# Time mix and channel mix of a decoder layer in one block, with other ways to take maxima in attention and in the quantised feed-forward part

## What was changed

Time mix and channel mix stand in one block, `mixes_pass`. The last two steps of time mix carry the normalisation, transposes, affine, mixing and splitting of channel mix's first group; the last group's output projection and residual stand inside the first group of channel mix. The norm factors of channel mix are computed in two halves on GpSimd (the first from groups 0 to 3), the root as a logarithm and an exponential on ScalarE; the weights are split by ScalarE (high) and GpSimd (low). In attention one instruction per tile adds the output and takes the maximum of the rows, and statistics and minimum stand behind later reductions of scores. The maximum over the partitions is a transpose on TensorE of the column read as 128 columns, and a reduction on VectorE. In the output pass the first group is rounded in pieces of 1, 1, 2 and 4 channel blocks, each just ahead of its use. The diff, cut:

```diff
-def time_mix_pass(nc, shared, dram):
...
+def mixes_pass(nc, shared, dram):
...
+        def first_of_channel(g):
+            return isinstance(g, int) and g == 0
+        def wait_mixed_key(eng, g, c):
+            if first_of_channel(g):
+                eng.wait_ge(cs["mixed"], c + 1)
+            else:
+                wait(eng, cs["mixed"], g, 2 * CC, 2 * c)
         with nc.Block() as block:
             @block.sync
             def _(sp):
                 sp.wait_ge(shared["k_stored"], 16 * PIECES * PARTS)
...
+                wait(sp, s["r"], G - 1, CC, CC - 1)
+                sp.dma_start(raw_v[:], dram["fWv"].rearrange("(k p) n -> p k n", p=P)).then_inc(cs["wv_in"], 16)
...
+                pool.wait_ge(shared["k_stored"], 16 * PIECES * PARTS)
+                pool.memset(c_xn[:, :, :, 0:1], 0.0).then_inc(s["zeros"], 1)
+                def low_weights(n, raw, parts):
+                    pool.wait_ge(cs["w_hi"], n)
+                    pool.tensor_tensor(parts[1][:], raw, parts[0][:].bitcast(F32), ALU.subtract).then_inc(cs["w_lo"], 1)
+                def factors(part):
+                    a, z = FACTORS_OF[part]
+                    msum, var, vpe, t, rstd, shift = (small[:, i, a:z] for i in (0, 1, 2, 3, 7, 8))
+                    done = part * FACTOR_STEPS
+                    def link(ins):
+                        nonlocal done
+                        done += 1
+                        ins.then_inc(cs["factor"], 1)
+                        pool.wait_ge(cs["factor"], done)
+                    pool.wait_ge(s["stats"], z)
+                    link(pool.tensor_tensor(msum, stats[:, a:z, 1], stats[:, a:z, 4], ALU.add))
+                    link(pool.tensor_tensor(t, stats[:, a:z, 1], stats[:, a:z, 4], ALU.subtract))
+                    link(pool.tensor_tensor(var, stats[:, a:z, 2], stats[:, a:z, 5], ALU.add))
+                    link(pool.tensor_tensor(t, t, t, ALU.mult))
+                    link(pool.tensor_scalar(t, t, 0.25, None, ALU.mult))
+                    link(pool.tensor_scalar(var, var, 1.0 / C, None, ALU.mult))
+                    link(pool.tensor_tensor(var, var, t, ALU.add))
+                    link(pool.tensor_scalar(vpe, var, EPS, None, ALU.add))
+                    pool.wait_ge(cs["root"], 2 * part + 2)
+                    link(pool.tensor_tensor(t, rstd, rstd, ALU.mult))
+                    link(pool.tensor_tensor(t, t, vpe, ALU.mult))
+                    link(pool.tensor_scalar(t, t, -0.5, 1.5, ALU.mult, ALU.add))
+                    link(pool.tensor_tensor(rstd, rstd, t, ALU.mult))
+                    link(pool.tensor_tensor(shift, msum, rstd, ALU.mult))
+                    link(pool.tensor_scalar(shift, shift, -0.5, None, ALU.mult))
+                def difference(g):
+                    for c in range(CC):
+                        wait(pool, cs["xn"], g, CC, c)
+                        wait(pool, cs["mixed"], g, 2 * CC, 2 * CC - 1, back=1)
+                        pool.tensor_tensor(pair(diff, c), c_xn[:, c, :, 1:T + 1], c_xn[:, c, :, 0:T], ALU.subtract).then_inc(cs["diff"], 1)
+                def step(g):
+                    for half in range(2):
+                        pool.tensor_tensor(two(xs, g, half), two(xs, g, half), two(x1s, g, half), ALU.add).then_inc(cs["sum"], 1)
+                    if within(g + 1):
+                        difference(g + 1)
+                low_weights(1, raw_k[:], w_k)
+                factors(0)
+                pool.wait_ge(s["zeros"], 10)
+                difference(0)
+                wait(pool, s["den_s"], G - 1)
+                low_weights(2, raw_v[:], w_v)
+                factors(1)
+                groups(pool, step, 1)
...
                 def step(g, i):
                     if within(g + 1):
                         affine(g + 1, 1 - i)
+                    else:
+                        channel_affine(0)
...
                     if within(g + 2):
                         normalise(g + 2)
+                    elif g + 2 == G:
+                        act.wait_ge(cs["factor"], FACTOR_STEPS)
+                        wait(act, s["transposed"], G - 1, CC, CC - 1)
+                        channel_normalise(0)
+                    else:
+                        mixed_parts(0)
...
                     wait(act, s["arg_gate"], g)
                     act.activation(gate[:], gate[:], ACT.Exp, bias=GATE_LOG, scale=-1.0).then_inc(s["gate"], 1)
+                    if g == G - 1:
+                        channel_normalise(1)
...
+                def root(part):
+                    a, z = FACTORS_OF[part]
+                    act.wait_ge(cs["factor"], part * FACTOR_STEPS + 8)
+                    act.activation(small[:, 4, a:z], small[:, 2, a:z], ACT.Ln).then_inc(cs["root"], 1)
+                    act.wait_ge(cs["root"], 2 * part + 1)
+                    act.activation(small[:, 7, a:z], small[:, 4, a:z], ACT.Exp, scale=-0.5).then_inc(cs["root"], 1)
+                def high_weights(raw, parts, came):
+                    act.wait_ge(cs[came], 16)
+                    act.activation(parts[0][:], raw, ACT.Copy).then_inc(cs["w_hi"], 1)
...
+                def mixed_parts(g):
+                    for c in range(CC):
+                        wait_mixed_key(act, g, c)
+                        if c == 0:
+                            wait(act, cs["hid"], g, HC, HC - 1, back=1)
+                        act.activation(k_parts[0][:, c, :], xk[:, c, :], ACT.Copy).then_inc(cs["k_hi"], 1)
...
+                            wait(act, cs["hid"], g, HC, k)
+                            if first_of_channel(g) and k == 0:
+                                wait(act, s["num"], G - 1)
...
+                        act.activation(gated[:, half, :], ps_r[:, half, :], ACT.Tanh, scale=0.5).then_inc(cs["th"], 1)
+                    if first_of_channel(g):
+                        root(1)
+                    if within(g + 1):
+                        channel_affine(g + 1)
+                        mixed_parts(g + 1)
+                    if within(g + 2):
+                        if isinstance(g, int) and g == 0:
+                            act.wait_ge(cs["factor"], 2 * FACTOR_STEPS)
+                        channel_normalise(g + 2)
                 for j in range(GT):
                     normalised(0, j)
@@ -532,6 +726,12 @@
                 normalise(1)
                 for g in range(G):
                     step(g, g % 2)
+                    if g == 1:
+                        high_weights(raw_k[:], w_k, "wk_in")
+                    if g == G - 4:
+                        root(0)
+                high_weights(raw_v[:], w_v, "wv_in")
+                groups(act, channel_step, 2)
...
+                def new_values(g):
+                    wait(dve, s["new"], g, CC + 1, CC)
                     wait(dve, s["v"], g, CC, CC - 1)
                     dve.tensor_tensor(at(ev), at(e_new), sequences(ps_v), ALU.mult).then_inc(s["ev"], 1)
+                def denominator(g):
                     wait(dve, s["old"], g)
                     dve.tensor_tensor_scan(whole(den_s), whole(e_old), whole(e_new), 0.0, ALU.mult, ALU.add).then_inc(s["den_s"], 1)
+                def sums(g):
...
                         weighted_mean(g - 1)
                     if within(g + 1):
                         low_part(g + 1, 1 - i)
+                    new_values(g)
+                    if not within(g + 1):
+                        mix(0, xk, F_TMK)
+                    denominator(g)
+                    if not within(g + 1):
+                        low_mixed(0)
                     sums(g)
                     if within(g - 1):
...
+                def mix(g, buf, factor):
+                    for c in range(CC):
+                        wait(dve, cs["diff"], g, CC, c)
+                        dve.scalar_tensor_tensor(pair(buf, c), pair(diff, c), col(factor, c), c_xn[:, c, :, 0:T],
+                                                 ALU.mult, ALU.add).then_inc(cs["mixed"], 1)
+                def low_mixed(g):
+                    for c in range(CC):
+                        wait(dve, cs["k_hi"], g, CC, c)
+                        wait_mixed_key(dve, g, c)
+                        dve.tensor_tensor(k_parts[1][:, c, :], xk[:, c, :], k_parts[0][:, c, :].bitcast(F32),
+                                          ALU.subtract).then_inc(cs["k_lo"], 1)
...
+                        if k > 0:
+                            wait(dve, cs["hi"], g, HC, k - 1)
+                            wait(dve, cs["square"], g, HC, k - 1)
+                            dve.tensor_tensor(squares[1][:, k - 1, :], square[:, (k - 1) % 4, :],
+                                              squares[0][:, k - 1, :].bitcast(F32), ALU.subtract).then_inc(cs["lo"], 1)
+                        if first_of_channel(g) and k == 2:
+                            mix(0, xr, F_TMR)
+                        if first_of_channel(g) and k == 5:
+                            residual(G - 1)
+                    if within(g + 1):
```

(124 more changed lines are left out.)

389 lines of the change are left out of this document (134 added, 255 removed).

## The computation

```python
# RWKV layer on y = layernorm(x)
xn = layernorm(y, ln1_g, ln1_b); xx = time_shift(xn)
k = (xn * tmk + xx * (1 - tmk)) @ Wk.T
v = (xn * tmv + xx * (1 - tmv)) @ Wv.T
sr = sigmoid((xn * tmr + xx * (1 - tmr)) @ Wr.T)
x1 = y + sr * wkv(time_decay, time_first, k, v) @ Wo.T    # time mix
xn = layernorm(x1, ln2_g, ln2_b); xx = time_shift(xn)
xk = xn * f_tmk + xx * (1 - f_tmk)
xr = xn * f_tmr + xx * (1 - f_tmr)
kk = square(relu(xk @ fWk.T))                              # 1024 hidden units
x = x + x1 + sigmoid(xr @ fWr.T) * (kk @ fWv.T)            # channel mix
# cross attention, residual x, then
def quantize_a16(x):                                       # one maximum over all of x
    scale = 32767.0 / clip(max(abs(x)), 1e-8)
    return clip(round(x * scale), -32768, 32767) / scale
hidden = gelu(quantize_a16(layernorm(x)) @ W_in_q + b_in)
x = x + quantize_a16(hidden) @ W_out_q + b_out
```

## Baseline

| | before |
|---|---|
| median of 3 runs | 937.15 us |
| the profiled execution's own time | 938.23 us |
| its span in the trace | 936.4 us |
| TensorE matmul busy | 779.8 us (83%) |
| VectorE busy | 691.3 us (74%) |
| ScalarE busy | 551.1 us (59%) |
| GpSimd busy | 149.8 us (16%) |
| mean granted TensorE clock | 0.925 |

### One profiled run, no edit

The page is one execution under the profiler, slowest core; times in us unless marked ns, Lnnn a source line. Parts: engine busy times, 40 slices in busy tenths (PEclk is TensorE's granted clock), DMA queues, the critical chain, the costliest instruction groups (busy, mean ns, idle before and its releaser), DMA issues. The chain is left out here.

```text
span 936.4 us, 14776 instructions
## 1 busy us (share of the span) xinstructions
PE 779.8 (83%) x5192; PEld 598.6 (64%) x5200; DVE 691.3 (74%) x1100; ACT 551.1 (59%) x867; POOL 149.8 (16%) x124
## 2 busy tenths in 40 slices
PE   4859999998389999999995583899998956983998
PEld 4738888886268887788983242566666633441998
DVE  1828999998577667676654974787888656994897
ACT  2659998876254455544444462355555534876993
POOL 2710000000202222022207940000000003230000
PEclk9969999999679999999996887699999996997899
DMA  9950000000200000000007398266655000000112
GB/s 239 234 69 1 1 1 1 1 1 0 86 16 1 1 0 0 0 0 0 0 1 183 92 190 215 37 127 122 111 103 104 4 6 0 1 0 0 40 58 83
DMA packets 48614, 49.88 MB, mean 53 GB/s; under 512 B 15961, under 2 KB 44633, under 8 KB 46905
## 3 DMA queue, kind: packets, MB, share of 16 engines
q1 hardware_dynamic: 48561, 49.18, 23.9%
HBM read 33.37 MB, written 15.40 MB: 52 GB/s over the span
## 5 line engine op out<-in xcount | busy, mean ns | idle before, releaser
L892 PE MATMUL c_ps_h<-c_xk,c_wk 128*128 128x512 f32 x384 | 98.8, 408 | 18.7 <-DVE c_xk L831 9.7
L892 PEld LDWEIGHTS c_ps_h<-c_xk,c_wk 128*128 128x128 f32 x384 | 70.9, 193 | 44.4 <-DVE c_square L857 20.0
L1285 DVE TENSOR_REDUCE a_top<-a_ps_s 128x4 f32<-128x480 f32 x128 | 78.1, 650 | 27.9 <-PE a_ps_s L1367 27.0
L900 PE MATMUL c_ps_o<-c_wv,c_squares 128*128 128x256 f32 x768 | 94.2, 284 | 0.0
L1266 ACT ACTIVATE a_probs<-a_ps_p 120x512 f32<-120x512 f32 x128 | 70.1, 590 | 40.7 <-PE a_ps_p L1381 40.5
L900 PEld LDWEIGHTS c_ps_o<-c_wv,c_squares 128*128 128x128 f32 x768 | 92.7, 192 | 0.1
L1713 PE MATMUL o_ps<-w_out,o_hi 128*128 128x256 f32 x256 | 63.9, 290 | 15.8 <-DVE o_lo L1681 15.7
L1367 PE MATMUL a_ps_s<-k_pack,q_pack 97*128 97x120 bf16 x512 | 52.7, 232 | 26.6 <-DVE a_top L1285 14.2
L784 ACT ACTIVATE c_square<-c_ps_h 128x512 f32<-128x512 f32 x64 | 38.3, 598 | 61.7 <-PE c_ps_h L892 58.9
L1367 PEld LDWEIGHTS a_ps_s<-k_pack,q_pack 97*128 97x128 bf16 x512 | 35.7, 104 | 49.6 <-DVE a_top L1285 23.7
L1713 PE MATMUL o_ps<-w_out,o_lo 128*128 128x256 f32 x256 | 62.9, 286 | 0.0
(11 more groups left out here) (263 smaller groups left out, 1836.9 us busy)
## 6 DMA issues: line engine op xcount, KB each, us to landing
q_parts<-p_q_parts SPq DMA_DIRECT2D x24, 256.0 KB, 5.4
q_pack<-q_parts SPq DMA_DIRECT2D x16, 384.0 KB, 5.3
xs<-in_x SPq DMA_DIRECT2D x4, 1024.0 KB, 13.1
q_pack<-q_parts SPq DMA_DIRECT2D x16, 256.0 KB, 6.1
out<-xs SPq DMA_DIRECT2D x16, 256.0 KB, 2.2
k_parts<-k_parts_all SPq DMA_DIRECT2D x12, 240.0 KB, 8.1
k_pack<-k_parts SPq DMA_DIRECT2D x16, 180.0 KB, 5.6
q_pack<-q_parts SPq DMA_DIRECT2D x16, 128.0 KB, 6.3
```

The source lines that it names most:

```text
L892: last = pe.matmul(ps_h[h % 2][:], w_k[w_part][:, k, h * P:(h + 1) * P], k_parts[x_part][:, k, :], start=(n == 0 and k == 0), stop=(n == l ...
L900: last = pe.matmul(banks[j // 2][:, (j % 2) * C:(j % 2 + 1) * C], acts[:, k, j * P:(j + 1) * P], weight[:, k, :], start=(n == 0 and k == 0 ...
L1285: dve.tensor_reduce(top[:, tile, quad * 4:quad * 4 + 4], ps_s[n % 2][:, 0:4 * S2].rearrange("p (h s) -> p h s", h=4), AX.X, ALU.max, negat ...
```

## Forecast, written ahead of the run

Time mix was taken as bound by TensorE (busy 165.39 of 172 us), with the loss at its seam to channel mix. Terms 11 + 3 + 6.5 + 2 = 22.5 us off 937.15 gave 915 us, range 905 to 924.

## On the chip

Run time went down by 2.7%.

| | before | after |
|---|---|---|
| median | 937.67 us (4 runs, 936.16 to 941.21) | 912.38 us (4 runs, 910.58 to 913.75) |
| ratio | | 0.9729, 95% interval 0.9708 to 0.975 |
| profiled execution: its time, span | 938.23, 936.4 us | 910.58, 908.8 us |

What follows compares the result with a forecast made beforehand.

Steps and rivals of the forecast that it cites:

- TensorE would start the hidden units early: Seam of the mixes: group 0's hidden units start after TensorE's last projections, stalling after two until VectorE finishes time mix.
- The last z was to move by about 3 us: Time mix's last group: two mixes and two subtractions add about 3 us, moving the last z from 234.83 to about 238.
- the outputs would start near 261 us: Channel mix's first group: first output matmuls start near 261 instead of 280.57, 19 us earlier.
- 238, plus 18.8, less 4, plus 6: Output start: last z; hidden matmuls to outputs; start already done; moved residual, second mix and last projection.
- group 1 would give back about 5 us: Channel mix's group 1: GpSimd's second half of factors and the sums stand ahead of its difference, costing about 5 us.
- time mix would lose about 3 us: Time mix: weight splitting, table loads and slower VectorE cost about 3 us.
- Net for the block: Time and channel mix: 19 us earlier outputs, less about 5 and about 3 given back, net 11 us.
- Attention, 3 us forecast: Attention: third maximum no longer held up, fourth sets the pace; about 0.2 us per sequence, 3 us in all.
- The column's maximum, 6.5 us forecast: Output and hidden passes: waits of 6.12 and 2.26 us for GpSimd replaced by transpose and reduction, about 1 us each; 6.5 won.
- about 2 us stays: Output pass: rounding before the first product shrinks from 3.89 us to one channel; the same work follows, about 2 us kept.
- Slower by waits for GpSimd in all eight steps of time mix, 941 us: Time mix: GpSimd holds shared buffers, stalling ScalarE 3 us per step, more at group 1; 941 us; chance of slower 0.03.

## Afterwards

### Why the prediction was right, and where its terms were not

The main cause of the 25.3 us is the joined block: with it alone the kernel took 922.86 us against 936.83, 14.0 us of the total. The preparation of channel mix's first group had stood between time mix's last z and the first products; 45.7 us from that z to the first output matmul became 21.9.

- That TensorE would start the hidden units early, stall until VectorE was through time mix's last group, and then go on: right. It made two blocks from 229.0, stalled, and went on at 238.4. But behind its last z VectorE stood idle for 0.94 us, as ScalarE's ReLU came behind its splitting of the value weights; the prediction named no wait for ScalarE. The last z was to move by about 3 us; measured from the last scan it moved by 1.5 (20.1 to 21.6 us).
- That the outputs would start near 261 us, 19 us earlier: too late. The prediction's own terms (238, plus 18.8, less 4, plus 6) add up to 258.8. The outputs began at 257.4, 23.2 us earlier by the traces' clocks and 21.4 counted from time mix's first scan.
- That group 1 would give back about 5 us because GpSimd's second half of the factors and its sums stand ahead of the difference: right. Of the 21.4 us at the outputs 15.8 were left at channel mix's last group. With the difference put ahead of both, and ScalarE's share of it moved forward too, the kernel took 908.75 us, 3.6 less. The wait itself was 3.9 us; the low clock behind it was no term of the forecast.
- That time mix would lose about 3 us to weight splitting, table loads and slower vector operations: too much. From its first scan to its last it took 146.4 us for 145.4 before, 1.0 us more. TensorE was busy for 145.6 of the 146.4 us and for all of the 145.4, so it set the pace and the other engines had the room.
- Net for the block: 11 us forecast, 14.0 measured; the start at the outputs and time mix's loss were the mis-sized terms.
- Attention, 3 us forecast from 0.2 us a sequence with the fourth maximum as the next limit: right in mechanism. TensorE's 1.03 us wait became 0.42, a sequence went from 10.57 to 10.30 us, attention gained 4.0 us between its first and last row copy. With the add and the maximum as two instructions again but the statistics still moved, attention was 3.0 us shorter than before: the order of the work matters more there than the fusing.
- The column's maximum, 6.5 us forecast: from the column to the maximum on all rows it took 6.4 us in the output pass and 2.5 in the hidden pass, and takes 1.0 and 1.1, as forecast. The output pass ended 5.3 us sooner. The hidden pass gained nothing (82.0 us before, 82.1 after). The step that failed is that a wait taken off GpSimd is won: GpSimd, free earlier, added the output bias 3.6 us behind the column in place of 9.2, beside VectorE's scaling, whose four instructions took 3.41 us in place of 1.38. The first hidden matmul came 10.0 us behind the column, and 9.4 before. With the first group's bias held back it came after 7.6, though that kernel lost 8.7 us in all, as the later groups' bias then fell on the scaling. With the maximum left on GpSimd and only the mixes joined the scaling took 1.38 us.
- Rounding in pieces, "about 2 us stays": not borne out. With the first group rounded in halves again the kernel took 911.92 us, no more than 912.38. The pieces bring the first product forward by 3.0 us, but ScalarE has the same rounding to do and TensorE waits for it between channel blocks; 30 us behind the column both kernels had made the same number of products, and from the column to the end both take 77 us. The pass was limited there by ScalarE's work, busy without a pause, and not by the start of the product. The output pass's 5.3 us are the column's alone.
- Slower by waits for GpSimd in all eight steps of time mix, 941 us: excluded by the 1.0 us above.

The total landed 2.6 us from 915 with terms that missed both ways: 3 to 5 too little for the block (14.0 us by the run, 15.8 by the trace) and 1 for attention, 3 too much for the hidden pass and the rounding together. That they nearly cancel is luck.

### What to carry to other kernels

At a seam between two passes, look for what the second pass's first group needs and make it on whatever engine idles under the first pass; here it was worth 14 us of 937, and only about 3 of them were TensorE's unbroken run. Then look at the queue that was given the extra work, at the second group too: a side engine that does everything in the order in which it was written made the next group wait, and a change of order, on it and on ScalarE, gave 3.6 us more. A shorter wait or an earlier start counts only when the next engine in line has no fixed work to do first and when the engine set free does not land on another's instructions.

### What the runs showed of the hardware

Beside GpSimd some of VectorE's instructions were held up and others were not. While GpSimd split a weight of 2048 columns (237.32 to 241.87), VectorE's multiplication with one input in PSUM took 0.64 us each (0.67 to 0.69 elsewhere), and the subtraction with both inputs in SBUF took 3.34 us in place of 0.68, to 242.42, just past GpSimd's end. The Trainium skill, page "SBUF — State Buffer", section "Who interferes with whom", says that a VectorE instruction with two SBUF inputs contends with a GpSimd instruction that reads SBUF and that one with at most one such input, outside the two-port modes, does not; the trace agrees with both. VectorE's scaling has one SBUF tensor as its input and took 3.41 us beside GpSimd, 1.37 to 1.38 without it. The same section of the Trainium skill says of `tensor_scalar` that it can enter a two-port mode and can then contend with GpSimd. The 3.41 us fit that; which mode the scaling was in no run shows.

GpSimd's all-reduce over partitions shows 0.38 us of work in the profile, but its result came 2.3 us behind the column in the hidden pass and 6.1 us in the output pass. The transpose and reduction that replace it take 0.48 and 0.29 us in the hidden pass, 0.32 and 0.29 in the output pass. Why the two waits for GpSimd differ stays open.

The clock granted to TensorE was 0.50, the lower level, for 6 us behind a wait of 3.88 us at group 1 of channel mix. It stayed at 1.00 there when that wait was gone and TensorE's next wait was one of 1.76 us.
